# A transformer layer between two expert layers: the attention's norms, its first chunk and its combine steps taken apart and dealt to other engines

## The diff under test

- The norm of a norm is taken from one set of row statistics: the second scale is (var * (1 + eps) + eps^2) to the power of -0.5, and h comes straight from x. z is computed by ScalarE, one row tile at a time, and so is h for the second norm. Before, VectorE did both, four tiles in one go.
- For chunks 1 to 3 the combine moves from VectorE to GpSimd (two operations on the whole chunk). Statistics, h, z and the second norm become separate events of one or a few row tiles at positions of their own; positions of turns, projections and splits change.
- GpSimd computes -mean * scale for ScalarE's bias in extra small operations.
- In the first chunk q and k are split by VectorE (sum, rest, last) with ScalarE's casts between; before, GpSimd split q and VectorE split k.
- The first chunk's k products are put in the stack by ScalarE's DMA queue, q's by SyncE's; before, all twelve by SyncE's.
- The shared expert's up matmuls all come first, with three pairs of PSUM banks in place of two; both down products come after the first chunk's projections, in two banks. The 56 filler matmuls become 5, 4 and 4.
- The rotary tables of chunks 2 and 3 are loaded at list positions of their own.

```diff
     def pe_up(self, pe, k):
         c, j = divmod(k, HC)
-        if k >= 2:
-            pe.wait_ge(self.a_ready, k - 1)
-        pe.matmul(self.pG[k % 2], self.W.Wgs[:, P * j:P * j + P], self.hT[:, self.rows(c)], start=True, stop=True)
-        pe.matmul(self.pU[k % 2], self.W.Wus[:, P * j:P * j + P], self.hT[:, self.rows(c)], start=True,
+        n = len(self.pU)
+        if k >= n:
+            pe.wait_ge(self.a_ready, k - n + 1)
+        pe.matmul(self.pG[k % n], self.W.Wgs[:, P * j:P * j + P], self.hT[:, self.rows(c)], start=True, stop=True)
+        pe.matmul(self.pU[k % n], self.W.Wus[:, P * j:P * j + P], self.hT[:, self.rows(c)], start=True,
                   stop=True).then_inc(self.up_done, 1)
...
-NORM2_AT = (6.5, 9.5, 12.5)
-NORM_AT = ((-3, -2, -1), (-15, -14, -10), (-14, -4, -1), (-14, -2, 0))
-TURN_AT = (0, -4, 1.0, 2.5)
-PROJ_AT = ((6, 7, 14, 15), (-1, 1.5, 9, 10), (6, 7, 14, 14), (6, 7, 14, 15))
-SPLIT_AT = ((9.2, 16.4, 0), (4.7, 12.2, 2), (9.2, 17.2, 0), (9.2, 17.2, 0))
+STAT2_AT, NORM2_AT, H2_AT, TURN2_AT = 8.5, 9, (13, 15, 17, 19), 20.5
+COMB_AT = (None, -16, -13.1, -10.1)
+STAT_AT = (None, (-15.5, -15.5, -15.5, -15.5), (-9, -9, -7, -7), (-7, -7, -3, -3))
+NORM_AT = (-3, -15, -5, -1)
+H_AT = ((-2,) * 4, (-14,) * 4, (1, 1, 3, 3), (1, 1, 3, 3))
+Z_AT = ((33, 33, 35, 35), (5, 5, 7, 7), (5, 7, 9, 11), (5, 7, 9, 11))
+TURN_AT = (0, -4, 4, 4)
+PROJ_AT = ((6, 7, 14, 15), (-1, 1.5, 9, 10), (8, 10, 16, 18), (8, 10, 16, 18))
+SPLIT_AT = (((9.2,) * 5, (16.4,) * 5), ((4.7, 6.7, 8.7, 10.7, 12.7), (12.2, 14.2, 16.2, 18.2, 20.2)),
+            ((11.7,) * 4 + (17.1,), (19.7,) * 4 + (25.1,)), ((11.7,) * 4 + (17.1,), (19.7,) * 4 + (25.1,)))
+ROTARY_AT = {0: 3, 1: 26}
...
-        shared = SharedExpert(nc, ctx, "att", W, C.hT, x_sb, BACK, NCH, [flat_bank(pS[0]), flat_bank(pS[1])],
-                              [flat_bank(pT[0]), flat_bank(pT[1])], flat_bank(pS[2]), sg)
+        shared = SharedExpert(nc, ctx, "att", W, C.hT, x_sb, BACK, NCH, [flat_bank(pS[0]), flat_bank(pS[1]), pO[:, :]],
+                              [flat_bank(pT[0]), flat_bank(pT[1]), flat_bank(pT[2])],
+                              [flat_bank(pS[2]), flat_bank(pT[2])], sg)
...
+        def stack_products(eng, c, which):
+            eng.wait_ge(s_split[which], c + 1)
+            to = qs[:, c % 2, :, :] if which == 0 else ks[:, :, c % 2, :]
+            for m, k in enumerate((Q_PARTS, K_PARTS)[which]):
+                eng.dma_start(to[m:P:HD, :, :], split[which][:, k, :]).then_inc(s_stack[which], 16)
...
+            def shifts(to, c, scale):
+                ch.link(pool.tensor_tensor(minus_mean[:, :], mv[:, CH * c:CH * c + CH, 0], minus_one[:, :], ALU.mult))
+                ch.link(pool.tensor_tensor(to[:, CH * c:CH * c + CH], minus_mean[:, :], scale, ALU.mult))
+
+            def norm(c):
+                pool.wait_ge(s_var, nth_norm["norm", c])
+                pool.tensor_tensor(both_rstd[:, c, 1, :], both_var[:, c, 1, :], minus_half[:, 1, :], ALU.pow
+                                   ).then_inc(s_rstd, 1)
+                ch.link(pool.tensor_tensor(both_rstd[:, c, 0, :], both_var[:, c, 0, :], minus_half[:, 0, :], ALU.pow))
+                shifts(shift, c, both_rstd[:, c, 0, :])
+                pool.sem_inc(s_shift, 1)
+
+            def norm2(c):
+                pool.wait_ge(s_var, nth_norm["norm2", c])
+                ch.link(pool.tensor_tensor(rstd2[:, CH * c:CH * c + CH], mv[:, CH * c:CH * c + CH, 1],
+                                           minus_half[:, 0, :], ALU.pow))
+                shifts(shift2, c, rstd2[:, CH * c:CH * c + CH])
+                pool.sem_inc(s_shift, 1)
+
+            def comb(c):
+                pool.wait_ge(C.gathered["m1"][c], 16)
+                if c >= BACK:
+                    pool.wait_ge(shared.added, c - BACK + 1)
+                rows = slice(CH * c, CH * c + CH)
+                ch.link(pool.tensor_tensor(z[:, rows, :], z[:, rows, :],
+                                           C.prob[:, rows].unsqueeze(2).to_broadcast([P, CH, D]), ALU.mult))
+                pool.tensor_tensor(x_sb[:, rows, :], x_sb[:, rows, :], z[:, rows, :], ALU.add).then_inc(s_chunk, 1)
 
             def do_split(c, which, i):
-                if (c, which) != (0, 1):
+                if c >= 1:
                     split_part(pool, ch, c, which, i)
...
+            ch.link(pool.memset(minus_half[:, :, :], -0.5))
+            ch.link(pool.memset(minus_one[:, :], -1.0))
+            norm(0)
+            pool.wait_ge(s_h, CH)
+            comb(1)
+            norm(1)
+            walk(main, {"norm": norm, "norm2": norm2, "comb": comb, "split": do_split, "max_split": max_split})
...
+            def zrow(t):
+                c, n = divmod(t, CH)
+                act.wait_ge(s_shift, nth_norm["norm", c])
+                act.activation(z[:, t, :], x_sb[:, t, :], ACT.Identity, scale=both_rstd[:, c, 0, n:n + 1],
+                               bias=shift[:, t:t + 1]).then_inc(s_z, 1)
+
+            def h2(t):
+                act.wait_ge(s_shift, nth_norm["norm2", t // CH])
+                act.activation(h[:, t, :], z[:, t, :], ACT.Identity, scale=rstd2[:, t:t + 1],
+                               bias=shift2[:, t:t + 1]).then_inc(s_h2, 1)
+
+            def cast(which, n):
+                act.wait_ge(s_sum, 2 * which + 1 + n)
+                act.activation(split[which][:, n, :], part[:, which, n, :], ACT.Copy).then_inc(s_cast, 1)
+
+            for k in range(shared.steps):
                 shared.act_silu(act, k)
             turn(0)
-            shared.act_silu(act, shared.steps - 1)
-            walk(early[early.index(("turn", 0)) + 1:], {"turn": turn})
+            for which in range(2):
+                for n in range(2):
+                    cast(which, n)
+            stack_products(act, 0, 1)
+            turn(1)
             act.wait_ge(s_va, 1)
             walk(main, {"turn": turn, "v": v, "max_turn": max_turn, "out": out, "turned": turned,
-                        "turn2": turn2, "drain": drain})
+                        "turn2": turn2, "drain": drain, "zrow": zrow, "h2": h2})
...
-            def norm(c, s):
-                lo, hi = CH * c, CH * c + CH
...
+            stats_at = {}
+
+            def stat(t):
+                c = t // CH
+                dve.wait_ge(s_chunk, c)
+                stats_at["norm", c] = ch.mark(dve.bn_stats(stats[:, t, :], x_sb[:, t, :]))
+
+            def stat2(t):
+                dve.wait_ge(s_free, job["out", t, 2] + 1)
+                stats_at["norm2", t // CH] = ch.mark(dve.bn_stats(stats[:, t, :], z[:, t, :]))
+
+            def aggregate(c, which):
+                dve.wait_ge(s_v, stats_at[which, c])
+                for t in range(CH * c, CH * c + CH):
                     last = dve.bn_aggr(mv[:, t, :], stats[:, t, :])
                 ch.link(last)
-                dve.tensor_scalar(mv[:, lo:hi, 1], mv[:, lo:hi, 1], EPS, None, ALU.add).then_inc(s_var, 1)
-                norms[0] += 1
+
+            def norm(c):
+                rows = slice(CH * c, CH * c + CH)
+                if c == 0:
+                    dve.wait_ge(C.gathered["m1"][c], 16)
+                    for t in range(CH * c, CH * c + CH):
+                        last = dve.scalar_tensor_tensor(x_sb[:, t, :], z[:, t, :], C.prob[:, t:t + 1], x_sb[:, t, :],
+                                                        ALU.mult, ALU.add)
+                    ch.link(last)
+                    for t in range(CH * c, CH * c + CH):
+                        stats_at["norm", c] = ch.mark(dve.bn_stats(stats[:, t, :], x_sb[:, t, :]))
+                aggregate(c, "norm")
+                dve.tensor_scalar(both_var[:, c, 0, :], mv[:, rows, 1], EPS, None, ALU.add)
+                dve.tensor_scalar(both_var[:, c, 1, :], mv[:, rows, 1], 1.0 + EPS, EPS * EPS, ALU.mult, ALU.add
+                                  ).then_inc(s_var, 1)
+
+            def hrow(t):
+                c, n = divmod(t, CH)
+                dve.wait_ge(s_rstd, c + 1)
+                dve.tensor_scalar(h[:, t, :], x_sb[:, t, :], mv[:, t, 0:1], both_rstd[:, c, 1, n:n + 1],
+                                  ALU.subtract, ALU.mult).then_inc(s_h, 1)
+
+            def norm2(c):
+                aggregate(c, "norm2")
+                rows = slice(CH * c, CH * c + CH)
+                dve.tensor_scalar(mv[:, rows, 1], mv[:, rows, 1], EPS, None, ALU.add).then_inc(s_var, 1)
...
+            def sum0(which):
+                dve.wait_ge(s_rope, 2 * which + 2)
+                a, b = part[:, which, 0, :], part[:, which, 1, :]
+                dve.tensor_tensor(a, a, b, ALU.add).then_inc(s_sum, 1)
+
+            def rest0(which):
+                a, b = part[:, which, 0, :], part[:, which, 1, :]
+                dve.wait_ge(s_sum, 2 * which + 1)
+                dve.wait_ge(s_cast, 2 * which + 1)
+                dve.tensor_tensor(b, a, split[which][:, 0, :], ALU.subtract).then_inc(s_sum, 1)
+
+            def last0(which):
```

(141 more changed lines are left out.)

19 lines of the change are left out of this document (6 added, 13 removed).

## The computation

```python
x = x + 0.5 * ffn(layernorm(x))       # experts: top 1 of 7 routed ones, and one shared expert for every row
x = x + attn_block(layernorm(x))      # 16 heads of 8, rotary, causal window of 125, then its own GELU MLP
x = x + 0.5 * ffn(layernorm(x))

# inside attn_block(z), z = layernorm(x):
h = layernorm(z) * n1w + n1b          # a norm of a norm
Q, K, V = h @ wq.T, h @ wk.T, h @ wv.T; Q, K = rotary(Q), rotary(K)
z = z + softmax(Q @ K.T / sqrt(8) + mask) @ V @ wo.T * ls1
h2 = layernorm(z) * n2w + n2b
z = z + (gelu(h2 @ w1.T + b1) @ w2.T + b2) * ls2
```

## The kernel as it stood

| | before |
|---|---|
| time, median of 3 runs | 500.87 us (499.05 to 501.02) |
| profiled execution, its own time | 498.4 us |
| its span | 496.6 us |
| TensorE matmul busy | 423.4 us, 85% |
| VectorE busy | 282.6 us, 57% |
| ScalarE busy | 200.9 us, 40% |
| GpSimd busy | 165.6 us, 33% |
| mean granted TensorE clock | 0.95 of full |

### One profiled run, no edit

The page is one execution under the profiler, slowest core; times in us unless marked ns, Lnnn a source line. Parts: engine busy times, 40 slices in busy tenths (PEclk is TensorE's granted clock), DMA queues, the critical chain, the costliest instruction groups (busy, mean ns, idle before and its releaser), DMA issues. The chain is left out here.

```text
span 496.6 us, 12557 instructions
## 1 busy us (share of the span) xinstructions
PE 423.4 (85%) x4859; PEld 311.9 (63%) x4859; DVE 282.6 (57%) x1109; ACT 200.9 (40%) x441; POOL 165.6 (33%) x222
## 2 busy tenths in 40 slices
PE   0998599999898877787788789787997898999995
PEld 0846599996563234445445566454685466999973
DVE  6552255553776778467766767604474643565634
ACT  1221245454110045445455567575532333545430
POOL 4147133334152472063226410103441471333330
PEclk9999799999999898897799999898998999999999
DMA  9997760000915023021002200000000014000024
GB/s 245 160 310 225 218 186 28 22 28 28 222 34 155 14 69 108 4 77 46 25 4 78 68 5 5 4 4 2 1 2 0 26 50 129 22 23 28 21 83 114
DMA packets 42858, 35.68 MB, mean 72 GB/s; under 512 B 4752, under 2 KB 37392, under 8 KB 42704
## 3 DMA queue, kind: packets, MB, share of 16 engines
q1 hardware_dynamic: 40080, 29.42, 23.7%
q0 software_dynamic: 2432, 5.00, 3.1%
q10 hardware_dynamic: 288, 0.47, 0.3%
HBM read 17.34 MB, written 11.05 MB: 57 GB/s over the span
## 5 line engine op out<-in xcount | busy, mean ns | idle before, releaser
L637 PE MATMUL m_bank<-m_xsT,m_expert_up 128*128 128x128 f32 x704 | 86.5, 277 | 0.0
L1100 DVE CUSTOM_DVE_ANT_0 att_shared_sg<-att_scores,masks 128x188 bf16<-128x188 f32 (+1 forms) x256 | 73.9, 345 | 21.9 <-PE att_scores L1220 19.0
L1006 ACT ACTIVATE att_shared_aT<-att_turned 128x512 f32<-128x512 f32 (+1 forms) x128 | 67.8, 583 | 40.5 <-PE att_turned L1255 40.1
L637 PEld LDWEIGHTS m_bank<-m_xsT,m_expert_up 128*128 128x128 f32 x704 | 83.1, 194 | 0.0
L170 POOL DMA_INDIRECT m_results<-expert_results,row_of_slot x44 | 42.2, 958 | 79.7 <-ACT expert_results L381 76.9
L529 DVE TENSOR_TENSOR m_aT<-m_bank,m_sg 128x512 f32<-128x512 f32 x44 | 30.4, 691 | 61.6 <-ACT m_sg L392 61.6
L647 PE MATMUL m_bank<-m_expert_down,m_aT 128*128 128x128 f32 x352 | 46.7, 276 | 1.0 <-DVE m_aT L529 1.0
L1272 PE MATMUL att_out<-att_shared_aT,att_v_ones 128*16 128x128 f32 x992 | 43.6, 296 | 3.5 <-issue 1.3
L647 PEld LDWEIGHTS m_bank<-m_expert_down,m_aT 128*128 128x128 f32 x352 | 42.8, 192 | 1.4 <-DVE m_aT L529 1.4
L328 POOL DMA_INDIRECT m_sorted_rows<-h_rows,m_put_at x32 | 31.1, 972 | 36.6 <-DVE m_put_at L482 27.4
L362 ACT ACTIVATE m_xsT<-m_bank 128x128 f32<-128x128 f32 x44 | 12.2, 277 | 66.3 <-PE m_bank L626 66.3
(11 more groups left out here) (169 smaller groups left out, 723.0 us busy)
## 6 DMA issues: line engine op xcount, KB each, us to landing
att_k_stack<-att_split SPq DMA_DIRECT2D x24, 128.0 KB, 2.5
att_q_stack<-att_split SPq DMA_DIRECT2D x24, 128.0 KB, 2.5
m_sorted_rows<-m_xs SPq DMA_DIRECT2D x2, 1419.0 KB, 18.4
m_xs<-m_sorted_rows SPq DMA_DIRECT2D x4, 516.0 KB, 5.4
m_results<-zeros SPq DMA_DIRECT2D x2, 1024.0 KB, 8.9
z_rows<-m_results SPq DMA_DIRECT2D x8, 256.0 KB, 4.0
Wg<-L_ffn_Wg SPq DMA_DIRECT2D x1, 1792.0 KB, 22.1
Wu<-L_ffn_Wu SPq DMA_DIRECT2D x1, 1792.0 KB, 18.4
```

Of the source, the lines that this page charges most:

```text
L637: last = pe.matmul(bank_of[i % 2][:, P * c:P * c + P], wup[:, i % 2, k, P * c:P * c + P], xsT[:, i % 2, :], start=True, stop=True)
L1006: act.activation(dst, src, ACT.Exp).then_inc(s_exp, 1)
L1100: dve.tensor_tensor_reduce(junk[:, n % 4, keys], pS[bank % 3][:, i, keys], table, 1.0, -3e38, ALU.add, ALU.max, mx[:, t % 4, col:col + 1]) ...
```

## Expected

The prediction took attention as bound by a latency chain ahead of its first scores, then by TensorE, waiting only for VectorE or GpSimd. 500.9 less 9 (front), 8 (waits) and 1 (clock) gave 482.9; predicted 483 us, 8 in 10 between 473 and 493.

## Timing with the edit

The edit saved 3.8% of the run time.

| | before | after |
|---|---|---|
| median time | 499.96 us (495.78 to 501.02, 4 runs) | 480.1 us (479.72 to 480.4, 4 runs) |
| ratio, 95% interval | | 0.9617 (0.9559 to 0.9675) |
| span of the profiled execution | 496.6 us | 478.3 us |
| attention's first matmul | 119.62 | 121.42 |
| first rotary product | 140.65 | 137.93 |

The kernel is 19.9 us faster. Counted from attention's first matmul, the first scores come after 34.07 us in place of 43.07 (9.0 less), and the phase from there to the last output takes 166.07 us in place of 178.57 (12.5 less). Ahead of attention the trace after is 1.8 us longer and behind it 1.4 us longer, where nothing was changed: 9.0 + 12.5 - 1.8 - 1.4 = 18.3 us, the difference of the two spans.

What follows compares the result with a forecast made beforehand.

Steps and rivals of the forecast that it cites:

- Ahead of the first scores, 9 us forecast: Front of attention: first rotary product some 3.5 us earlier, then 5.5 us less to the first scores, 9 us together.
- The two queues overlap: First chunk's stacks: q ready about 2.5 us before k, so first scores about 16.5 us behind the rotary product, not 22.0.
- The second chunk's norm no longer trails: Ahead of the first scores: this norm, now half done by GpSimd beforehand, no longer comes last; within the front's 9 us.
- Main phase, 8 of 14 us of waits saved: After first scores: TensorE waits 8.5 us for GpSimd's maxima parts, 5.5 us for VectorE's maxima; 8 us saved.
- four-tile norm pieces on VectorE: Main phase: TensorE's 14 us of waits were said to be mostly stalls of 2 to 3 us behind four-tile norm pieces.
- Clock, 1 us forecast: Main phase: granted clock 0.74 in one stretch with stalls; fewer stalls may give 1 to 2 us, 1 counted.
- The other side, GpSimd overloaded by the combines: Later chunks: GpSimd's 2.9 us waits in every tile, 16 us more, clock drops, near 505 us; slower in all: 0.04.
- The sum: Whole kernel: 500.9 - 9 - 8 - 1 = 482.9 us, everything behind attention unchanged.

## Looking back

### Why the prediction held, and which of its steps did not

The change makes the kernel 19.9 us faster (499.96 to 480.1 us, ratio 0.9617, 0.9559 to 0.9675); 483 us with 473 to 493 had been forecast. **The main causes are two:** a shorter chain ahead of the first scores, 8.9 us lost when that part alone was put back (489.0 us), and the end of stalls of TensorE in the main phase, 11.7 us lost when that part alone was put back (491.8 us). The largest single item found in the second is an order on GpSimd: with the second norm (its last statistics on VectorE and its power on GpSimd) merely moved back ahead of the split of the row maxima, the kernel took 488.05 us, 8.0 us more, and three stalls of 2.9 us returned.

- *Ahead of the first scores, 9 us forecast* (3.5 up to the first rotary product, 5.5 from there): 9.0 us in the trace, 4.5 and 4.5. One part was forecast 1 us too small and the other 1 us too large, so that the sum came out exactly is luck. For the first part the forecast named a down product of 3.84 us and the second round of statistics, and both stood in the way. Before, h was ready 17.1 us into attention, and TensorE was through with its other work by then: its weight load for the turn waited 0.46 us for h. With one round h is ready at 13.5 us, and the weight load, with the down product out of its way, waits 0.37 us. With the down product still there TensorE would, as an estimate from these figures, have come to the turn some 3.4 us behind h; what each of the two is worth alone was not measured. The earlier h is 3.6 of the 4.5 us; the rest lies between the turn and the rotary product.
- *The two queues overlap*: this step failed. With k's stack put back on the one queue the kernel took 477.3 us, and the first scores came 1.5 us sooner (the loads of the rotary tables moved behind k's stack with it, so the two are not separated). What made the stacks ready sooner was the split: q ready for its stack 6.1 us behind the first rotary product and k 8.4 us, in place of 10.2 for the first of them. Before, VectorE and GpSimd split q and k side by side, and VectorE's 128x512 fp32 sum took 1.64 us; alone, in the changed kernel, the same sum takes 0.69 us.
- *The second chunk's norm no longer trails*: this step held, and it was needed. This norm was the last thing before: its h was written until 160.0 us, TensorE had waited 1.66 us for it, and the turn came at 160.1, with the first scores at 162.7. After, its turn is at 149.5 and the scores wait for the k stack.
- *Main phase, 8 of 14 us of waits saved*: the wait for GpSimd's maxima parts fell from 8.5 to 1.3 us and that for VectorE's maxima from 5.5 to 0.6, so 12.1 of 14 were saved. But new waits of 3.6 and 4.3 us came up, for the k stacks of chunks 2 and 3, whose split now stands later in the list; with the old pieces and places they were gone. All idle time of TensorE in the phase fell by 6.4 us, and that is what the 8 stand against.
- *The reason given for it, four-tile norm pieces on VectorE, was half wrong.* With four tiles in a row again on the new engines the kernel took 482.0 us, with the work back on VectorE in small pieces 482.1 us. With both, and combine and norm in one stretch of 2.6 us on VectorE at their old, earlier place, it took 486.9 us, 6.8 more; how much of that is the length of the stretch and how much the place is open, as one of the stalls there was GpSimd waiting 5.74 us for variances. The waits for GpSimd came from the order there: in the kernel before it stood idle for 6.87 us for the variances, with the split of the maxima behind it.
- *Clock, 1 us forecast*: this term was far too small. TensorE's busy time for the same instructions fell by 6.1 us (143.24 to 137.16), the granted clock rising from 0.90 to 0.93. With the main phase's old pieces back it was 141.78 us at 0.91. So what the main phase gained came about half as idle time (6.4 us) and half as busy time at the higher clock (6.1 us).
- *The other side, GpSimd overloaded by the combines* (505 us): it did not happen. GpSimd's work in the main phase rose by 6.5 us, and a stall of 1.05 us behind a combine is what shows of it. The clock did fall at one place: in the 11.5 us around the first scores it was 0.85.
- *The sum*: the forecast adds up to 18 us, the medians give 19.9. The main phase was taken as 9 us and gave 12.5 in the trace; there it is offset by 3.2 us more ahead of attention and behind it, where nothing was changed. That the total lies so near the forecast is in part luck.

### What to carry to other kernels

On an engine that works in order, look at what stands idle in front of a small operation that others need: here the place of one power of 1 us, which waits for another engine, ahead of or behind the split was worth 8.0 us, more than spreading the work (1.9) or moving it to another engine (2.0) did alone. The sum of busy time of a helper engine says little: 14.5 us more of it on VectorE, in small pieces, cost 2.0 us. A second queue is worth trying alone, as it can make the transfers it was to speed up land later.

### What the runs showed of the hardware that was not expected

- Stalls cost clock as well: with three stalls of 2.9 us put back, TensorE's busy time from the first scores to the last output rose from 137.16 to 141.34 us, for the same instructions, beside 6.6 us more of idle time; the granted clock was 0.91 in place of 0.93.

```profile
154.48:331.60 177.12, 141.34 (x3007) 86.58 (x3007) 103.70 (x626) 98.73 (x218) 62.23 (x115) 0.91 0.13 35
```

- Six DMAs of 128 KB on a second queue, beside the first queue's six and 512 KB of table loads, landed 5.1 us after issue (median); on the same queue behind the others, and ahead of the loads, 2.5 us.
- A VectorE sum of two 128x512 fp32 tiles took 0.69 us alone and 1.64 us while GpSimd ran the same kind of operation.
